# A Perceiver-style network of twelve blocks on one core: half-array matmul tiles and the place of the last weights

### What is the reference?

```python
# layer 0, cross attention: features of the keys, per head
kf = relu((ctx @ Wk.T + bk) per head @ Wkf.T)      # Wkf is 16 x 64, 16 heads
# layer 0, feed-forward (one shared expert, one small routed one)
h = silu(x @ sh_gate.T) * (x @ sh_up.T)            # 1024 wide
out = h @ sh_down.T + weight * (silu(x @ r_gate.T) * (x @ r_up.T)) @ r_down.T
# layer 2, feed-forward
mod = 0.1 * tanh(attn @ A)
gate_pre = h @ W_in.T + (mod * (h @ A)) @ B        # 1024 wide
out = silu(gate_pre) * (h @ W_up.T) @ W_down.T
# layer 3, feed-forward: 16 routed and 2 shared experts, 176 wide
hj = relu(u @ w1[j] + b1[j])
out = u + sum_j gating[:, j] * (hj @ w2[j] + b2[j])  # all 18 are computed
```

### Which lines change?

In the sweep each feature product of 128 contracted rows and 512 columns becomes two, of rows 0 to 63 and of rows 64 to 127 (the weights are block-diagonal), with 256 columns each and into two banks. In the three feed-forwards the product's upper half of the output goes to partitions 64 to 127 of PSUM, so that the 64 latent rows stand twice, once for each half of the width or of the expert pair; activations and transposes then work on 128 partitions. Halves of sums are added at the end. The last six pieces of the last feed-forward (pairs 3 to 8) are loaded into `keysT` once stage 9 has its scores, and the ring is not used for them.

```diff
+F3_LATE = [f"f3_experts{n}" for n in range(3, NE // 2)]
...
+        late = [n for n, (_, name, _) in enumerate(pieces) if runs(9) and name in F3_LATE]
+
         def W(name):
             n = piece_no[name]
+            if n in late:
+                a = pieces[n][2] * late.index(n)
+                return keysT[:, :, :].rearrange("p k n -> p (k n)")[:, a:a + pieces[n][2]]
...
+        def rows_of(c):
+
+            return slice(T * c, T * c + T)
+
+        def wide_product(pe, b, src, w, n):
+
+            for k in range(KT):
+                for c in range(2):
+                    a = 2 * n * k + n * c
+                    ins = pe.matmul(ps[rows_of(c), b, 0:n], src(k), w[:, a:a + n], start=k == 0, stop=k == KT - 1, skip_group_check=True)
+            return ins
...
+        def split_down(pe, b, src, w):
+
+            for m in range(4):
+                for c in range(2):
+                    ins = pe.matmul(ps[rows_of(c), b, 0:D], src[:, m, T * c:T * c + T], w[:, (4 * c + m) * D:(4 * c + m + 1) * D],
+                                    start=m == 0, stop=m == 3, skip_group_check=True)
+            return ins
...
-            for name, at in (("f0_gate", 0), ("f0_up", 1024)):
+            for b, name in enumerate(("f0_gate", "f0_up")):
                 weights_here(pe, name)
-                for c in range(2):
-                    for k in range(KT):
-                        ins = pe.matmul(psf[0:T, at + 512 * c:at + 512 * c + 512], xnT[:, k, 0, :], W(name)[:, k * 1024 + 512 * c:k * 1024 + 512 * c + 512],
-                                        start=k == 0, stop=k == KT - 1)
-                ins.then_inc(sem("f0_part_psum"), 1)
+                wide_product(pe, b, lambda k: xnT[:, k, 0, :], W(name), 512).then_inc(sem("f0_part_psum"), 1)
...
-            for m in range(9):
-                if m in (0, 8):
-                    pe.wait_ge(sem("f0_hidden"), since("f0_hidden", m // 8 + 1))
-                ins = pe.transpose(psf[:, T * m:T * m + T], f0_act[:, 128 * m:128 * m + 128], C("ident")[0:T, 0:T])
-            ins.then_inc(sem("f0_hT_psum"), 1)
+            pe.wait_ge(sem("f0_hidden"), since("f0_hidden", 1))
+            for m in range(4):
+                pe.transpose(ps[:, 2, 128 * m:128 * m + 128], f0_act[:, 128 * m:128 * m + 128], C("ident"))
+            pe.wait_ge(sem("f0_hidden"), since("f0_hidden", 2))
+            pe.transpose(ps[:, 3, 0:T], f0_small, C("ident")[0:T, 0:T]).then_inc(sem("f0_hT_psum"), 1)
...
-            for m in range(8):
-                ins = pe.matmul(bank(6, D, T), f0_h[:, m, :], W("f0_down")[:, m * D:(m + 1) * D], start=m == 0, stop=m == 7)
-            ins.then_inc(sem("f0_out_psum"), 1)
+            split_down(pe, 6, f0_h, W("f0_down"))
+            pe.wait_ge(sem("f0_small_hT"), 1)
+            pe.matmul(bank(5, D, T), f0_small_h, w[:, 512:768], start=True, stop=True).then_inc(sem("f0_out_psum"), 1)
...
-            link(dve, "dve", dve.tensor_tensor(x[:, :], x[:, :], bank(6, D, T), ALU.add))
+            for c in range(2):
+                link(dve, "dve", dve.tensor_tensor(x[:, :], x[:, :], ps[rows_of(c), 6, 0:D], ALU.add))
...
-            act.activation(f0_act[:, 0:1024], psf[0:T, 0:1024], ACT.Tanh, scale=0.5).then_inc(sem("f0_tanh"), 1)
+            act.activation(f0_act, bank(0), ACT.Tanh, scale=0.5).then_inc(sem("f0_tanh"), 1)
...
-                hidden("f2_gate", 0, 4, False)
-                hidden("f2_gate", 1, 5, False)
-                hidden("f2_up", 0, 1, True)
+                weights_here(pe, "f2_gate")
+                wide_product(pe, 4, lambda k: f2_hT[:, k, :], W("f2_gate"), 512)
+                weights_here(pe, "f2_up")
+                wide_product(pe, 5, lambda k: f2_hT[:, k, :], W("f2_up"), 512).then_inc(sem("f2_ups_psum"), 1)
 
             mha_tensor(pe, 8, 8.5, meanwhile)
-            hidden("f2_up", 1, 3, True).then_inc(sem("f2_ups_psum"), 1)
...
-                ins = pe.matmul(bank(4 + c, 512, T), f2_modT, w[0:16, 32 + 512 * c:544 + 512 * c], start=False, stop=True)
+                ins = pe.matmul(ps[rows_of(c), 4, :], f2_modT, w[0:16, 32 + 512 * c:544 + 512 * c], start=False, stop=True, skip_group_check=True)
...
-            busy(pe, 13, 7)
+            busy(pe, 8, 7)
...
+            split_down(pe, 6, f2_h, W("f2_down")).then_inc(sem("f2_out_psum"), 1)
...
-                    ins = pe.matmul(ps[0:T, 1 + n % 2, 0:2 * FF], xnT[:, k, 0, :], W(f"f3_experts{n}")[:, 2 * FF * k:2 * FF * (k + 1)],
-                                    start=k == 0, stop=k == KT - 1)
+                    for e in range(2):
+                        a = 2 * FF * k + FF * e
+                        ins = pe.matmul(ps[T * e:T * e + T, 1 + n % 2, 0:FF], xnT[:, k, 0, :], W(f"f3_experts{n}")[:, a:a + FF],
+                                        start=k == 0, stop=k == KT - 1, skip_group_check=True)
...
-                for i in range(4):
-                    ins = pe.transpose(ps[0:FH, 3 + n % 2, T * i:T * i + T], f3_hidden[n % 2][:, FH * i:FH * i + FH], C("ident")[0:T, 0:T])
+                for i in range(2):
+                    ins = pe.transpose(ps[0:FH, 3 + n % 2, 128 * i:128 * i + 128], f3_hidden[n % 2][:, FH * i:FH * i + FH], C("ident"))
...
-                    pe.wait_ge(sem("f3_added"), since("f3_added", 2 * n - 2))
-                for i in range(4):
-                    a = 4 * FF + D * i
-                    ins = pe.matmul(f3_out(n)[:, D * (i // 2):D * (i // 2) + D], f3_h[n % 2][:, i, :], W(f"f3_experts{n}")[0:FH, a:a + D],
-                                    start=i % 2 == 0, stop=i % 2 == 1)
+                    pe.wait_ge(sem("f3_added"), since("f3_added", n - 1))
+                for i in range(2):
+                    for e in range(2):
+                        a = 4 * FF + D * (2 * e + i)
+                        ins = pe.matmul(f3_out(n)[T * e:T * e + T, :], f3_h[n % 2][:, i, e, :], W(f"f3_experts{n}")[0:FH, a:a + D],
+                                        start=i == 0, stop=i == 1, skip_group_check=True)
...
-                for e in (2 * n, 2 * n + 1):
-                    dve.scalar_tensor_tensor(x[:, :], f3_out(n)[:, D * (e % 2):D * (e % 2) + D], f3_gates[:, e:e + 1], x[:, :], ALU.mult, ALU.add)\
-                       .then_inc(sem("f3_added"), 1)
-                    dve.wait_ge(sem("f3_added"), since("f3_added", e + 1))
+                if n == 0:
+                    ins = dve.tensor_scalar(f3_sums, f3_out(n), f3_pair_gates[:, 0:1], None, ALU.mult)
+                else:
+                    ins = dve.scalar_tensor_tensor(f3_sums, f3_out(n), f3_pair_gates[:, n:n + 1], f3_sums, ALU.mult, ALU.add)
+                ins.then_inc(sem("f3_added"), 1)
+                dve.wait_ge(sem("f3_added"), since("f3_added", n + 1))
+            link(dve, "dve", dve.tensor_copy(f3_upper, f3_sums[T:128, :]))
+            link(dve, "dve", dve.tensor_tensor(x[:, :], x[:, :], f3_sums[0:T, :], ALU.add))
+            link(dve, "dve", dve.tensor_tensor(x[:, :], x[:, :], f3_upper, ALU.add))
...
-                        pe.wait_ge(sem(f"sw_features{g}"), u + 1)
-                        pe.matmul(ps[0:TILE, 4 + g, :], sw_kT[:, g, TILE * s:TILE * s + TILE], wf, start=True, stop=True)\
-                          .then_inc(sem(f"sw_features_psum{g}"), 1)
+                        for r in range(2):
+                            if g == 0:
+                                pe.wait_ge(sem(f"sw_features{r}"), u + 1)
+                            half = slice(64 * r, 64 * r + 64)
+                            ins = pe.matmul(ps[0:TILE, 4 + r, 256 * g:256 * g + 256], sw_kT[half, g, TILE * s:TILE * s + TILE],
+                                            wf[half, 256 * r:256 * r + 256], start=True, stop=True)
+                            if g == KT - 1:
+                                ins.then_inc(sem(f"sw_features_psum{r}"), 1)
...
-                        act.activation(sw_features[s % 2][:, 512 * g:512 * g + 512], ps[0:TILE, 4 + g, :], ACT.Relu)\
+                        act.activation(cut(sw_features[s % 2], KT, 512)[:, :, 256 * g:256 * g + 256], cut(ps[0:TILE, 4 + g, :], KT, 256), ACT.Relu)\
...
+                if late and name == "f3_experts1":
+                    sp.wait_ge(sem("x3_scores_psum"), since("x3_scores_psum", NC + 1))
+                    for k in late:
+                        load_late(k)
+
+            def load_late(n):
+                _, name, w = pieces[n]
+                a = piece_from[name]
+                sp.dma_start(W(name), io["weights"][:, a:a + w]).then_inc(sem("weights_late"), 16)
...
+                if n in late:
+                    continue
```

More of the change, by code:

```diff
@@ L367, in perceiver @@
             "expert_psum": (("f1_expert_psum", 5, 4), ("f3_expert_psum", 11, NE // 2)),
-            "expert_added": (("f1_added", 5, 4), ("f3_added", 11, NE)),
+            "expert_added": (("f1_added", 5, 4), ("f3_added", 11, NE // 2)),
             "out_psum": (("f0_out_psum", 2, 1), ("f1_lora_psum", 5, 1), ("x2_out_psum", 6, 1), ("f2_out_psum", 8, 1),
@@ L458, in weights_here @@
```

(81 more changed lines are left out.)

### Where does the old version spend its time?

How to read it: one execution, slowest core, us unless ns; L and a number is a source line. 1 busy time by engine, 2 the same in 40 slices (tenths; PEclk the granted TensorE clock), 3 DMA queues, 4 the chain that set the end, 5 groups by cost and what they waited for, 6 DMA issues and landing times.

```text
span 1440.7 us, 19368 instructions
## 1 busy us (share of the span) xinstructions
PE 1343.4 (93%) x6045; PEld 800.4 (56%) x6045; DVE 901.9 (63%) x2123; ACT 681.2 (47%) x1412; POOL 20.3 (1%) x41
## 2 busy tenths in 40 slices
PE   8999999999889998899989999999999999988987
PEld 5666666666534444444435665656565667643443
DVE  2555555555768888443778787878778787152244
ACT  2222222222105778113558787878778786211202
POOL 0000000000100000100000000000000000000000
PEclk9999999999799998799999999999999999999999
DMA  5000000000130000674000000000000001303013
GB/s 212 30 15 15 15 28 15 15 18 0 70 103 1 1 0 1 254 327 156 0 1 1 0 1 1 0 0 0 0 0 0 0 0 60 103 30 141 1 50 125
DMA packets 11796, 64.47 MB, mean 45 GB/s; under 512 B 1376, under 2 KB 2016, under 8 KB 8160
## 3 DMA queue, kind: packets, MB, share of 16 engines
q1 hardware_dynamic: 11312, 63.08, 12.1%
q10 hardware_dynamic: 432, 0.72, 0.1%
HBM read 63.72 MB, written 0.07 MB: 44 GB/s over the span
## 4 chain that ended last, share of the span: by engine, by line
PE 77%; ACT 10%; DVE 7%; issue 4%; DMA 2%; POOL 0%; SPq 0%; DVEq 0%; ACTq 0%; POOLq 0%; PEldq 0%
PE ps L2042 10%; PE ps L2008 9%; PE ps L1420 9%; PE ps L1384 6%; PE ps L1699 6%; PE ps L1427 6%; PE ps L2028 4%; PE ps L1407 3%; ACT wide L2399 2%; PE ps L478 2%; ACT wide L2402 2%; PE ps L2036 2%; PE ps L2536 2%; DVE x_keys L2231 2%; PE ps L2513 1%
## 5 line engine op out<-in xcount | busy, mean ns | idle before, releaser
L2008 PE MATMUL ps<-keysT,row_biases_sb 128*128 128x512 f32 (+1 forms) x416 | 189.4, 579 | 0.0
L2042 PE MATMUL ps<-vals,x_probsT 128*128 128x256 f32 x784 | 186.0, 379 | 0.3 <-ACT x_probsT L2419 0.3
L2042 PEld LDWEIGHTS ps<-vals,x_probsT 128*128 128x128 f32 x784 | 147.3, 190 | 53.6 <-issue 37.5
L1420 PE MATMUL ps<-ring,S 128*128 128x512 f32 (+1 forms) x392 | 134.6, 486 | 0.6 <-DVEq L1481 0.6
L1466 ACT ACTIVATE S<-ps 128x512 f32<-128x512 f32 x98 | 58.5, 597 | 157.1 <-PE ps L1427 157.1
L1502 DVE TENSOR_SCALAR S<-ps,mask_sb 128x256 f32<-128x256 f32 x49 | 23.7, 484 | 150.4 <-PE ps L1420 150.4
L1384 PEld LDWEIGHTS ps<-S 128*128 128x128 f32 x816 | 100.6, 194 | 25.7 <-issue 23.4
L2008 PEld LDWEIGHTS ps<-keysT,row_biases_sb 128*128 128x128 f32 x416 | 77.6, 193 | 63.9 <-issue 49.0
L1699 PE MATMUL ps<-keysT,vals 128*128 (+2 forms) x208 | 106.2, 599 | 4.3 <-DVE vals L1779 3.1
L2028 PE MATMUL ps<-x_keys,x_q 128*128 128x512 f32 (+1 forms) x208 | 102.7, 575 | 1.9 <-DVE S L2242 1.9
L1420 PEld LDWEIGHTS ps<-ring,S 128*128 128x128 f32 x392 | 71.5, 190 | 56.1 <-issue 52.1
(11 more groups left out here) (427 smaller groups left out, 2040.7 us busy)
## 6 DMA issues: line engine op xcount, KB each, us to landing
ring<-weights SPq DMA_DIRECT2D x24, 1024.0 KB, 4.9
ring<-weights SPq DMA_DIRECT2D x8, 864.0 KB, 4.5
keysT<-ctxT SPq DMA_DIRECT2D x1, 6272.0 KB, 20.0
vals<-ctxN SPq DMA_DIRECT2D x1, 6272.0 KB, 21.3
S<-ctxT SPq DMA_DIRECT2D x12, 512.0 KB, 4.0
ring<-weights SPq DMA_DIRECT2D x6, 768.0 KB, 5.0
row_biases_sb<-row_biases SPq DMA_DIRECT2D x1, 1416.0 KB, 12.4
ring<-weights SPq DMA_DIRECT2D x1, 1008.0 KB, 10.2
```

The lines of the kernel that those rows point to most:

```text
L1420: ins = pe.matmul(ps[0:TILE, b, 0:m], sw_ctxT[ph][:, k, TILE * s:TILE * s + TILE], w[:, 512 + 768 * k + a:512 + 768 * k + a + m], start=k ...
L2008: ins = pe.matmul(ps[:, c % 3, 0:width(c)], x2_wk[:, k, :], ctxT[:, k, span(c)], start=k == 0, stop=k == KT - 1)
L2042: ins = pe.matmul(bank(6, D), x2_probsT[:, c % 2, 128 * s:128 * s + 128], ctxN[:, SUB * c + s, :], start=c == 0 and s == 0, stop=c == NC - ...
```

### How fast was the old version?

| | before |
|---|---|
| time, median of 3 (lowest to highest) | 1438.65 us (1436.98 to 1444.09) |
| profiled execution: its time, its span | 1442.85 us, 1440.7 us |
| mean granted clock of TensorE | 0.974 |
| PE busy | 1343.4 us, 93% |
| PEld (weight loads) busy | 800.4 us, 56% |
| DVE busy | 901.9 us, 63% |
| ACT busy | 681.2 us, 47% |
| share of PE in the chain that ended last | 77% |
| features of two neighbouring tiles of the sweep start at | 200.46 and 206.72 us |
| first feed-forward: VectorE ends its quantising at | 408.15 us |

### What was expected?

TensorE was taken to bound all three places, with half-array matmuls assumed to overlap. Gains of 38 us (sweep), 11.5 (last feed-forward), 4.5 (layer 0) and 6 (layer 2) summed to 60 us: 1378 us, range 1364 to 1398.

### Did it help?

Change in run time: -3.1%.

| | before | after |
|---|---|---|
| time, median of 4 (lowest to highest) | 1441.17 us (1436.98 to 1444.09) | 1395.80 us (1393.37 to 1399.52) |
| ratio to the kernel before | | 0.969, 95% interval 0.965 to 0.973 |
| span of the profiled execution | 1440.7 us | 1391.2 us |
| mean granted clock of TensorE | 0.974 | 0.978 |
| busy: PE, PEld, DVE, ACT | 1343.4, 800.4, 901.9, 681.2 us | 1285.5, 782.2, 896.0, 674.8 us |

The change gives 45.4 us by the medians and 49.5 us between the two profiled spans. The next table splits the spans at the first transposes of TensorE behind the sweep and at the normalisation that opens each stage (a `BATCH_NORM_STATS2` of VectorE), so that each row is the length of one stretch.

The account below looks back on a forecast made before the run.

Parts of the forecast that it names:

- the sweep's term: Sweep features: eight half-width loads set the pace, 0.99 us against 1.88 a tile; 0.78 us gained a tile, 38 us.
- The last feed-forward: Layer 3's feed-forward: both products shorten from 29.6 to 18.4 us and waits for weights vanish; 11.5 us gained in all.
- Layer 0: First feed-forward: shorter hidden product counts 2 us, halved activations 1, down product 1.8, extra addition costs 0.4; 4.5 us gained.
- Layer 2: Its feed-forward: second half of up leaves the chain, filling shrinks, modulation and down give 2.7 us; 6 us gained.
- The other side: Whole kernel: float32 tiles do not overlap and mode changes cost time, giving 1448 us; slower had chance 0.03.
- overlap in row tiles alone: Whole kernel: only row tiles run side by side, giving a time near 1388 us; no separate chance given.
- the first rival: Sweep: no float32 overlap, two changes of 0.25 us a tile lose 24 us; 15 returned elsewhere, 1448 us; slower 0.03.

### Why was the prediction right in its direction and too large?

**Main cause.** The time fell by 45.4 us, to 0.969, mainly because two float32 products on different halves of the array run side by side. With the sweep's half-height products alone the kernel took 1422.5 us against 1439.5, and with all of the change but the early loads of the last weights 1403.4. When the sweep's half-height instructions all ran on the same 64 rows (half of the features then come from wrong rows), it took 1474.1, slower than before: a tile's features took 1.92 us in place of 1.06. "TensorE: Matmul & The Clock Gate" of the Trainium skill, Part 3, states that products on different row or column groups run concurrently; the traces agree, with starts 6 to 7 ns apart and pairs following in 0.217 us. It also states that matmuls start in strict program order. The traces show otherwise, and the measurement decides: with both products of rows 0 to 63 issued ahead of the other two, the features still took 1.07 us in four couples, and the instruction that signals rows 0 to 63, fourth in the program, started seventh in all 49 tiles. The records do not say whether the engine or the translation of the program makes this order.

**Where it missed.** 1378 us were forecast and 1395.8 measured, within the range of 1364 to 1398, near its end: a gain of 60 us forecast, 45.4 measured. The step that failed is the size of the sweep's term: 38 us forecast, 22.2 measured. Three numbers in it were wrong; the first two made it too large, the third gave some back.
- The product's length before was taken as 1.88 us a tile, from its busy time. Busy spans reach into the next instruction (592 ns each, at starts 429 ns apart); in the chain of waits the same product took 1.72 us.
- The change between whole and half array was priced at one weight load of 0.12 us a tile. It costs about 0.4 us: nothing is loaded ahead across it, so the group at each side starts late, and the untouched sums rose from 1.71 to 1.90 us. With two more changes a tile and the same work the kernel took 1437.6 us, 15 us more. "TensorEngine Tiling (Array Packing)" of the Trainium skill, Key Properties, states that a change of tiling mode drains TensorE; the prediction had that rule only beside its sum, and the trace agrees with it, with about 0.2 us for a change.
- The eight weight loads were to set the pace at 0.99 us a tile. They did not: pairs follow each other in up to 0.217 us, 0.87 us for four, 0.12 us less.

Measured, a tile's features went from 1.72 to 1.06 us and its sums lost 0.19: 0.46 us net, times 49 is 22.5.

**The last feed-forward: 11.5 forecast, 11.7 measured.** The total came out right by luck, as its terms were off both ways. The two products of a pair of experts were priced at 2.04 us, by the pace of weight loads; at full clock they take 1.61 us (1.96 with the transposes) where they took 3.29. Without the waits for weights the prediction counted 2.5 us less, the wait that the trace of before showed. With these weights loaded through the four-slot ring again the last stretch took 38.9 us in place of 31.7, so the early loads are worth 7.2 us: once the products are shorter, a load of 4.3 us is no longer hidden. The shorter products alone then give 4.5 us. And 2.7 us were lost at half clock (0.50 from 1368.8 to 1375.6 us): the two rounds from 1370 us on took 6.66 us where two at full clock take 3.92.

**Layer 0: 4.5 forecast, 4.4 measured.** The hidden product no longer sets the time; the chain runs over VectorE's quantising to 385.1 us, as was said, and the down product took 1.95 us in place of 3.47.

**Layer 2: 6 forecast, 5.1 measured.** The second half of up left the chain and the filling shrank from 4.65 to 3.19 us. But the modulation took 1.42 us in place of 1.94 and the down product 3.70 in place of 3.68: side by side, yet at 1.2 GHz, as the granted clock was 0.50 from 1269.8 to 1280.0 us. What lowered it there was not tested. In the five kernels without this part of the change, the one before among them, the clock was also 0.50 for 7 to 13 us within this feed-forward.

**The other side.** That float32 tiles would not overlap is refuted, and so is overlap in row tiles alone: the down product of layer 0, split by columns, fell from 3.47 to 1.95 us with the same count and width of instructions, and these start in couples 6 to 7 ns apart. The second half of the first rival, the cost of changes, was real and close in size: 0.25 us for each change was said and about 0.2 found. It belonged in the sum.

**Outside the change.** 6.1 us of the 49.5 between the profiled spans lie in untouched stages, where the clock was 0.5 for other stretches. The medians differ by 45.4, so this is in part the luck of one profiled execution. The 43.4 us of the changed stretches are the better measure of the change.

### What carries over to other kernels?

Read a product's length from the chain or from the pitch of starts, not from its busy time, when it is to be halved. Half-array products pay for two changes of mode (0.4 us here for each visit), so put as many as PSUM holds into one visit; a visit that replaced 1.72 us of whole-array products kept only half of the ideal gain (0.46 of 0.86 us). And when a change shortens the work that hides a transfer, price the transfer again against the shorter work: early loads priced at a wait of 2.5 us were worth 7.2.

### What did the runs show of the hardware that was not expected?

- Half-height products on the same rows lost the full clock inside a loop that never idled: four stretches of 3.4 us at 0.5, with PE busy 3.40 of 3.40 us in them and 9.00 of 9.00 ahead of one, in the one profile of this kernel. In the sweeps with whole-array or overlapping products there was none.
- The order in which products of different row halves are issued made no difference (1.06 and 1.07 us), though two products on the same rows stood ahead of the first on the others: in all 49 tiles instructions of the later ones started first, and the fourth instruction of the program was the seventh to start.
- Six loads of 864 KB (5.2 MB) into SBUF beside a cross attention that reads from there cost it nothing: 62.0 us with and without them.
